# Side jobs of a streamed attention layer dealt out anew over the eight units of a step

## The edit

Each side job keeps its work; its place in the step changes, and the waits that guard bank 2 follow the new order. On PE, q and k are projected in quarters of two matmuls each (before: halves of four), v after them and not before; z's transposes are in the step that uses them and not in the step before; the two halves of the back projection are in `7B` and the next step's `0A` (before: `6B` and `7B`). On DVE and ACT the same jobs move to other units, and two small ACT jobs go behind the unit's exponentials. Two jobs of layer 0 (`y_finish`, `y_shift`) move by a step.

```diff
     def z_turn(t):
         e.wait_ge(s["zb_set"], T0 + t + 1)
-        if t >= 2:
-            e.wait_ge(s["qt_ev"], T0 + t - 1)
-        elif t == 1:
-            e.wait_ge(s["v_ev"], T0 + 1)
+        if t >= 6:
+            e.wait_ge(s["ht_ev"], T0 + t - 5)
+        elif t >= 1:
+            e.wait_ge(s["v_ev"], T0 + t)
...
     def v(t, part):
         if part == 0:
+            if t >= 3:
+                e.wait_ge(s["ot_ev"], T0 + t - 2)
+            elif t >= 1:
+                e.wait_ge(s["qt_ev"], T0 + t)
+        ins = project(t, 2, bank(k, 2), range(4 * part, 4 * part + 4))
...
+    def qk(t, i):
+
+        if i == 0:
             if t == 0:
                 e.wait_ge(s["wf_in"], 16 * (l + 1))
...
+        j = i // 4
+        ins = project(t, j, wide[:, j * 512:(j + 1) * 512], range(2 * (i % 4), 2 * (i % 4) + 2))
+        if i % 4 == 3:
             ins.then_inc(s["qk_mm"], 1)
...
     def qk_turn(t):
         e.wait_ge(s["tok_set"], T0 + t + 1)
-        if t >= 2:
-            e.wait_ge(s["ot_ev"], T0 + t - 1)
+        if t + 1 < NT:
+            e.wait_ge(s["zt_ev"], T0 + t + 2)
         else:
-            e.wait_ge(s["v_ev"], T0 + t + 2)
+            e.wait_ge(s["ht_ev"], T0 + t - 4)
...
     def side(a, slot):
-        if is_tile(a + 2):
-            if slot in ("0A", "0B"):
-                v(a + 2, int(slot == "0B"))
-            elif slot in ("1A", "1B"):
-                qk(a + 2, 0, int(slot == "1B"))
-            elif slot in ("2B", "3A"):
-                qk(a + 2, 1, int(slot == "3A"))
-        if slot == "2A" and is_tile(a - 1):
+        if slot == "0A" and is_tile(a - 2):
+            out_project(a - 2, 1)
+        elif slot == "2B" and is_tile(a + 1):
+            qk_turn(a + 1)
+        elif slot == "4B" and is_tile(a - 1):
             o_turn(a - 1)
-        elif slot == "4A" and is_tile(a + 1):
-            qk_turn(a + 1)
-        elif slot == "6A" and is_tile(a + 3):
-            z_turn(a + 3)
-        elif slot in ("6B", "7B") and is_tile(a - 1):
-            out_project(a - 1, int(slot == "7B"))
         elif slot == "7A" and is_tile(a - 3):
             h_turn(a - 3)
+        elif slot == "7B" and is_tile(a - 1):
+            out_project(a - 1, 0)
+        if is_tile(a + 2):
+            if slot == "1A":
+                z_turn(a + 2)
+            for i in {"2A": (0, 1), "2B": (2,), "3A": (3, 4), "3B": (5, 6), "4A": (7,)}.get(slot, ()):
+                qk(a + 2, i)
+            if slot in ("5B", "6A"):
+                v(a + 2, int(slot == "6A"))
...
     weigh(127)
+    out_project(NT - 2, 1)
...
-            if h == 0:
-                if is_tile(a - 2):
-                    residual(a - 2)
-                if is_tile(a - 1):
-                    o_norm(a - 1)
-            elif h == 1 and is_tile(a - 3):
+            if h == 0 and is_tile(a - 1):
+                o_norm(a - 1)
+            elif h == 1 and is_tile(a - 2):
+                residual(a - 2)
+            elif h == 2 and is_tile(a - 3):
                 l_stats(a - 3)
...
-            elif h == 3 and is_tile(a - 3):
+            elif h == 4 and is_tile(a - 3):
                 l_norm(a - 3)
-            elif h == 4 and is_tile(a + 2):
+            elif h == 5 and is_tile(a + 2):
                 squares(a + 2)
-            elif h == 5 and is_tile(a + 2):
+            elif h == 6 and is_tile(a + 2):
                 qk_norm(a + 2)
-            elif h == 6 and is_tile(a + 2):
-                sines(a + 2)
...
+            elif h == 7:
+                if is_tile(a + 2):
+                    sines(a + 2)
...
             if h == 1 and is_tile(a + 2):
+                z_evict(a + 2)
...
+            elif h == 3 and is_tile(a + 1):
+                qk_evict(a + 1)
+            elif h == 4 and is_tile(a + 2):
+                square(a + 2)
+            elif h == 5 and is_tile(a - 1):
+                o_evict(a - 1)
+            elif h == 6 and is_tile(a + 2):
                 v_evict(a + 2)
-                if l == 0 and a < 0:
-                    y_rstd(16 + 2 * a)
-                    y_rstd(17 + 2 * a)
-            elif h == 2:
-                if is_tile(a - 1):
-                    o_evict(a - 1)
-                if is_tile(a - 3):
-                    l_rstd(a - 3)
-            elif h == 3 and is_tile(a + 2):
-                square(a + 2)
-            elif h == 4 and is_tile(a + 1):
-                qk_evict(a + 1)
-            elif h == 5 and is_tile(a + 2):
-                r_norm(a + 2)
-            elif h == 6 and is_tile(a + 3):
-                z_evict(a + 3)
             elif h == 7 and is_tile(a - 3):
                 h_evict(a - 3)
             if is_tile(a) and u + 2 < 128:
                 weights(u + 2)
+            if h == 3 and is_tile(a - 3):
+                l_rstd(a - 3)
+            elif h == 5 and is_tile(a + 2):
+                r_norm(a + 2)
```

More of the change, by code:

```diff
@@ L898, in z_turn, with project @@
         ins.then_inc(s["zt_mm"], 1)
-    def project(t, j, out, part):
-        for kk in range(4 * part, 4 * part + 4):
+    def project(t, j, out, kks):
+        for kk in kks:
             lo = 1 if kk < 4 else 0
@@ L908, in v @@
         if part == 0:
+            if t >= 3:
[3 more added lines that the diff above has]
+        ins = project(t, 2, bank(k, 2), range(4 * part, 4 * part + 4))
+        if part:
+            ins.then_inc(s["v_mm"], 1)
+    def qk(t, i):
+        if i == 0:
             if t == 0:
                 e.wait_ge(s["wf_in"], 16 * (l + 1))
[L911 to L919, removed]
             e.wait_ge(s["zt_ev"], T0 + t + 1)
@@ L927, in qk @@
                 e.wait_ge(s["d_set"], T0 + t - 3)
-        ins = project(t, j, wide[:, j * 512:(j + 1) * 512], part)
-        if part:
+        j = i // 4
+        ins = project(t, j, wide[:, j * 512:(j + 1) * 512], range(2 * (i % 4), 2 * (i % 4) + 2))
+        if i % 4 == 3:
             ins.then_inc(s["qk_mm"], 1)
@@ L933, in o_turn @@
         e.wait_ge(s["on_set"], T0 + t + 1)
-        if t + 3 < NT:
-            e.wait_ge(s["v_ev"], T0 + t + 4)
+        if t + 2 < NT:
+            e.wait_ge(s["qt_ev"], T0 + t + 3)
         else:
@@ L968, in h_turn @@
         e.wait_ge(s["l_set"], T0 + t + 1)
[L969 to L972, removed]
+        if t + 5 < NT:
+            e.wait_ge(s["v_ev"], T0 + t + 6)
         elif t + 3 < NT:
@@ L1195, in t_vector @@
                 y_finish(13)
-            elif h == 3 and is_tile(a - 3):
+            elif h == 4 and is_tile(a - 3):
                 l_norm(a - 3)
-            elif h == 4 and is_tile(a + 2):
+            elif h == 5 and is_tile(a + 2):
                 squares(a + 2)
-            elif h == 5 and is_tile(a + 2):
+            elif h == 6 and is_tile(a + 2):
                 qk_norm(a + 2)
-            elif h == 6 and is_tile(a + 2):
-                sines(a + 2)
-            elif h == 7 and l == 0 and -2 <= a <= 0:
-                if a == -2:
+            elif h == 7:
+                if is_tile(a + 2):
+                    sines(a + 2)
+                if l == 0 and a == -2:
                     y_stats(14)
                     y_stats(15)
-                y_finish((12, 14, 15)[a + 2])
+                    y_finish(12)
+                elif l == 0 and a in (0, 1):
+                    y_finish(14 + a)
             if is_tile(a) and u + 2 < 128:
@@ L1295, in t_scalar @@
             if h == 1 and is_tile(a + 2):
-                v_evict(a + 2)
-                if l == 0 and a < 0:
-                    y_rstd(16 + 2 * a)
-                    y_rstd(17 + 2 * a)
-            elif h == 2:
-                if is_tile(a - 1):
-                    o_evict(a - 1)
-                if is_tile(a - 3):
-                    l_rstd(a - 3)
-            elif h == 3 and is_tile(a + 2):
-                square(a + 2)
-            elif h == 4 and is_tile(a + 1):
-                qk_evict(a + 1)
-            elif h == 5 and is_tile(a + 2):
-                r_norm(a + 2)
-            elif h == 6 and is_tile(a + 3):
-                z_evict(a + 3)
+                z_evict(a + 2)
+            elif h == 2 and l == 0 and a in (-2, -1):
+                y_rstd(16 + 2 * a)
+                y_rstd(17 + 2 * a)
+            elif h == 3 and is_tile(a + 1):
[5 more added lines that the diff above has]
+            elif h == 6 and is_tile(a + 2):
+                v_evict(a + 2)
             elif h == 7 and is_tile(a - 3):
@@ L1384, in t_gpsimd @@
             e.wait_ge(s["tab_set"], 2 * (a + 4))
-        if l == 0 and a in (0, 1):
-            y_shift(e, k, 12 + 2 * a)
-            y_shift(e, k, 13 + 2 * a)
+        if l == 0 and a in (0, 2):
+            y_shift(e, k, 12 + a)
+            y_shift(e, k, 13 + a)
         if a == NT - 2:
```

## What the kernel has to compute

```python
def _layer(x, ...):                       # called twice (DEPTH = 2)
    h = shift_token(x)                    # upper half of the width taken from the token before
    q, k, v = split(h @ wqkv, 3)          # 8 heads of 64
    q = l2norm(q) * qs;  k = l2norm(k) * ksc
    q, k = rotary_xpos(q, k)
    o = local_attention(q, k, v)          # windows of 512, causal, softmax
    x = x + o @ wo
    h = layernorm(shift_token(x)) * lg + lb
    a, g = split(h @ w1 + b1, 2)
    return x + (a * gelu(g)) @ w2 + b2
```

## Where the time went without the edit

| what | before |
|---|---|
| time, median of 3 (lowest to highest) | 2383.32 us (2382.88 to 2384.83) |
| profiled execution: own time, span of its slowest core | 2382.22 us, 2380.7 us |
| spans of the cores | 2366.1 to 2380.7 us |
| PE busy, share | 2121.9 us, 89% |
| DVE busy, share | 1192.3 us, 50% |
| ACT busy, share | 947.8 us, 40% |
| POOL busy, share | 764.9 us, 32% |
| 880 to 940 us (layer 0's stream) | PE 47.66 us, DVE 46.19 us, granted clock 0.89 |
| 1820 to 1880 us (layer 1's stream) | PE 45.94 us, DVE 49.33 us, granted clock 0.91 |

### Its profile

How to read it: one execution, slowest core, us unless ns; L and a number is a source line. 1 busy time by engine, 2 the same in 40 slices (tenths; PEclk the granted TensorE clock), 3 DMA queues, 4 the chain that set the end, 5 groups by cost and what they waited for, 6 DMA issues and landing times.

```text
span 2380.7 us, 38426 instructions; the slowest of 8 cores (2366.1 to 2380.7 us)
## 1 busy us (share of the span) xinstructions
PE 2121.9 (89%) x12720; PEld 1003.4 (42%) x12720; DVE 1192.3 (50%) x1690; ACT 947.8 (40%) x1625; POOL 764.9 (32%) x601
## 2 busy tenths in 40 slices
PE   4999999999996778879999999967878799999998
PEld 2443223233233455554444444434555444444443
DVE  3414777777766777874221112147778742211236
ACT  2413776666753565553210111045555532101121
POOL 1000134445555455542510310124444325103111
PEclk9999999999997999989999999979889899999999
DMA  9604301110124300013860345200000139503449
GB/s 214 175 1 101 68 1 36 36 36 36 37 68 127 100 13 15 12 40 67 139 105 1 59 75 101 47 25 15 12 14 14 40 65 146 98 1 62 80 139 308
DMA packets 53403, 162.32 MB, mean 68 GB/s; under 512 B 6016, under 2 KB 6784, under 8 KB 52704
## 3 DMA queue, kind: packets, MB, share of 16 engines
q0 software_dynamic: 30560, 90.19, 21.4%
q1 hardware_dynamic: 20352, 61.29, 7.9%
q10 hardware_dynamic: 2304, 8.39, 0.9%
HBM read 199.70 MB, written 25.17 MB: 94 GB/s over the span
## 4 chain that ended last, share of the span: by engine, by line
PE 75%; DVE 10%; issue 7%; DMA 5%; ACT 3%; DVEq 0%; POOL 0%; ACTq 0%; SPq 0%; POOLq 0%
PE psum L1615 25%; PE psum L1635 10%; PE psum L572 9%; PE psum L903 6%; PE psum L559 5%; PE psum L464 5%; PE psum L962 3%; PE psum L361 2%; PE psum L579 2%; PE psum L1047 2%; PE psum L1005 2%; DVE wst L629 2%; DMA sf<-scr_s 2%; DVE nm L1118 1%; DMA w<-wv_a 1%
## 5 line engine op out<-in xcount | busy, mean ns | idle before, releaser
L1615 PE MATMUL psum<-h2T,w1b 128*128 128x512 bf16 x2752 | 596.6, 379 | 3.7 <-DVE z L1754 3.1
L1615 PEld LDWEIGHTS psum<-h2T,w1b 128*128 128x128 bf16 x2752 | 268.5, 98 | 327.0 <-issue 5.6
L629 DVE TENSOR_SCALAR wst<-psum 128x1024 bf16<-128x1024 f32 x256 | 310.9, 1223 | 96.2 <-PE psum L559 96.1
L1687 ACT ACTIVATE gel<-psum,b1g 128x512 f32<-128x512 f32 (+1 forms) x176 | 111.3, 683 | 608.9 <-PE psum L1615 608.8
L692 ACT ACTIVATE wst<-psum 128x1024 bf16<-128x1024 f32 x256 | 258.2, 1021 | 142.9 <-PE psum L559 142.9
L1237 ACT ACTIVATE attn<-psum,nm 128x640 bf16<-128x640 f32 (+4 forms) x256 | 185.9, 726 | 247.3 <-DVE nm L1118 244.0
L572 PE MATMUL psum<-wst,va 128*128 128x512 bf16 x1024 | 269.0, 382 | 12.0 <-DVE us L636 8.5
L1741 DVE SCALAR_TENSOR_TENSOR h4a<-psum,b1a,gel 128x512 bf16<-128x512 f32 x136 | 96.0, 747 | 362.2 <-ACT gel L1687 361.8
L1635 PE MATMUL psum<-w2b,h4a 128*128 128x512 bf16 x1088 | 240.3, 380 | 0.0
L1005 PE MATMUL psum<-kz,qr 128*128 128x128 bf16 (+1 forms) x752 | 161.2, 263 | 78.6 <-DVE atT L1111 78.1
L1491 POOL DMA_DIRECT2D w1b<-w_f x88 | 48.5, 552 | 535.3 <-PE psum L1615 530.6
(11 more groups left out here) (119 smaller groups left out, 2722.2 us busy)
## 6 DMA issues: line engine op xcount, KB each, us to landing
w1b<-w_f POOLq DMA_DIRECT2D x84, 512.0 KB, 5.4
w2b<-w_f POOLq DMA_DIRECT2D x22, 512.0 KB, 9.3
xr<-x SPq DMA_DIRECT2D x16, 512.0 KB, 6.9
scr_xn<-xr ACTq DMA_DIRECT2D x16, 512.0 KB, 5.4
yx<-scr_xn SPq DMA_DIRECT2D x16, 512.0 KB, 3.4
scr_s<-yx SPq DMA_DIRECT2D x16, 512.0 KB, 2.6
z<-scr_xn SPq DMA_DIRECT2D x16, 512.0 KB, 7.5
xf<-x POOLq DMA_DIRECT2D x16, 512.0 KB, 7.1
```

The lines of the kernel that those rows point to most:

```text
L629: e.tensor_scalar(ws[:, i % 4, :], bank(k, 2 * (ring_item(i) % 3), 2), 0.0, None, ALU.max).then_inc(s["ev_dve"], 1)
L1615: ins = e.matmul(pair[:, nch * 512:(nch + 1) * 512], w[:, kk, ag * 128:(ag + 1) * 128], h2T[:, kk, half * 1024 + nch * 512:half * 1024 + ( ...
```

## Expected

Prediction: in the streams PE and DVE, neither full, wait for each other in turn. Gains of 45 us (full steps) and 6 us (twelve others), less 8 us at the starts, net 43 us: 2340 us, range 2306 to 2374 us.

## On the chip

Change in run time: +1.4%.

The kernel after takes 2417.24 us (median of 4 runs, 2416.20 to 2418.75) beside 2383.95 us for the kernel before: ratio 1.014, 95% interval 1.0123 to 1.0158, or 33 us more where 43 us less were forecast.

What follows compares the result with a forecast made beforehand.

Steps and rivals of the forecast that it cites:

- DVE's two waits for PE: Full steps, units 6 and 7: idle 0.94 and 1.31 us would go, 20 x 2.25 = 45 us gained.
- the root of q's and k's norms: Full step: DVE's 1.22 us wait for ACT stays, as this root still follows the exponentials, which follow DVE's maximum.
- come out of a lull at the low clock: PE in units 6 and 7: no heap of low-speed work after a lull, so 2.25 us a step go.
- The step that was read: One full step between normalisations of q and k, 1802.33 to 1825.63: 23.3 us, DVE idle 3.47 us in three waits.
- q and k of the second tile wait behind the first tile's turn: Each stream's start: 13 matmuls at 0.26 to 0.46 us come first, some 4 us a layer, 8 us lost.
- bank 2's hand-overs: Bank 2's new hand-overs, 1 us each, cost 3 us a step against 2.25: 2406 us; slower by over 0.2%, chance 0.12.

## Review

### Why the prediction was wrong

The main cause of the slowdown is two placements in the change that have nothing to do with dealing PE's work out evenly, and that hide a gain which is there. The kernel after took 2417.2 us against 2384.0 (ratio 1.014). With the LayerNorm's reciprocal root put one unit earlier on ACT, ahead of unit 2's exponentials and not behind unit 3's, the new order took 2378.0 us. With the finishing and shifting of layer 0's last two y tiles (`y_finish`, `y_shift`) put back by a step, it took 2402.0 us. With both it took 2362.2 us, 1% less than the kernel before in the same job (2384.9 us). By the ratios to that kernel the root is worth 41 us and the y tail 17, together 57, more than the 33 lost.

**That DVE's two waits for PE go, 0.94 + 1.31 = 2.25 us in each of 20 full steps, 45 us.** This step failed. A full step of layer 0 went from 22.0 to 22.2 us. Counted over all full steps of both layers and all cores, DVE idles for this long in a step (us):

| what DVE waits for, full step | before | after | both mended |
|---|---|---|---|
| PE | 2.65 | 2.57 | 1.79 |
| the LayerNorm's root on ACT | 0.00 | 1.24 | 0.00 |
| the root of q's and k's norms on ACT | 1.24 | 0.26 | 0.66 |

The prediction saw that the root of q's and k's norms follows the exponentials as before. It did not ask the same of the other small ACT job that the change moves, the LayerNorm's root. That one had stood ahead of a unit's exponentials. Behind them it makes DVE wait 36.5 us in 30 times on core 3, where it had been 4.0 us in 4, and DVE's unit 4 takes 3.86 us for some 2.1 us of work. In the old order, where nothing else was touched, moving the root behind unit 2's exponentials alone cost 24 us.

**That PE would no longer come out of a lull at the low clock.** This came true only once DVE's new wait was gone. In the kernel after, that wait left PE idle for 1.82 us, and of the matmuls that followed four took 1.89 us, the granted clock over 60 us windows of the full steps being 0.89 to 0.94. With both placements mended, the lull at that place is 0.72 us, the four matmuls take 1.03 us, the clock is 1.00 in the same windows, and a full step takes 20.5 us.

**The size of the gain.** Even then 22.0 - 20.5 = 1.5 us a step, some 30 us for 20 steps, were there and not 45. The step that was read took 23.3 us; the mean of the full steps was 22.0. Its two waits of 2.25 us, both in unit 7, are 1.25 us in the mean step, and others for PE remain or came anew, so that only 2.65 - 1.79 = 0.86 us went. The other 0.58 us came from a wait that the prediction took to stay, the one for the root of q's and k's norms: 1.24 us fell to 0.66.

**What the sum left out: two jobs of layer 0 that move by a step.** The description of the change says that they move, and the prediction never followed them. POOL shifts y tiles 14 and 15 in step 2 and not 1, 21.6 us later. SyncE's program has their stores ahead of eight loads of z and of the first LayerNorm's `sh`, so `sh` went out at 813.16 us and not 788.96, DVE stood still for 16.31 us, and everything behind it in its program with it. When only these jobs were put back, 17 us came back.

**That q and k of the second tile wait behind the first tile's turn, 4 us a layer.** The term is right: PE waited 3.3 us in layer 0 and 3.7 in layer 1 for POOL's rotated first tile, and not at all before. In layer 1 the time from the last addition of layer 0's MLP to the first maximum went from 29.0 to 32.5 us (median of the cores). In layer 0 it does not lengthen the start, where DVE no longer finishes y tile 14 (some 3 us). The sum missed the other end: half of tile 14's back projection now comes behind the last attention unit, and that tile's addition ends 8.2 us behind the last maximum of layer 0 instead of 4.5, and 8.4 instead of 4.9 in layer 1.

**That bank 2's hand-overs are the strongest way to a slower kernel, 2406 us.** The time came near that, by another way. The wait of v for the output's eviction is real, 28.4 us in 26 times on PE, but with the root moved ahead it is still 26.0 us, and the time is some 40 us lower. It does not account for the loss.

Three things stay open. How much of the last 0.85 us wait for the output's eviction could be had was not tried; nor was the root ahead of unit 3's exponentials alone. And layer 0's step from tile 1 takes 21.5 us with both mended against 18.2 before, which no run took apart.

### What to carry to other kernels

When side jobs are dealt out anew over engines that work in program order, look for each moved job, however small, at what now stands ahead of it and what that waits for: 0.5 us of work, placed behind operations of its engine that it did not need, cost some 40 us of 2417. Follow also the jobs that seem outside the change to the last queue that they feed: a store delayed by a step on one engine held an unrelated load behind it in the DMA issuer's program. And read a step's length from the mean of many, not from one.

### What the runs showed of the hardware

The wait removed and the time won differ. With the LayerNorm's root alone moved ahead, DVE's waits for it fell by 36.5 - 3.9 = 32.6 us on core 3, and the time by some 40 us. In a full step (all cores, both layers) DVE's waits for PE fell too, from 2.57 to 1.75 us, while its wait for the root of q's and k's norms rose from 0.26 to 0.67. The granted clock of the full steps rose with it, from 0.94 to 0.99; the same root moved behind the exponentials in the old order took it from 0.91 to 0.88. How much of the time is the clock's own was not measured. The windows of core 3 after the change (stretch, us; then busy us and count of PE, PEld, DVE, ACT, POOL; granted clock, DMA share, GB/s):
```profile
880.00:940.00 60.00, 48.66 (x481) 31.88 (x482) 48.54 (x86) 34.64 (x76) 33.36 (x28) 0.89 0.04 12
...
1760.00:1820.00 60.00, 50.15 (x503) 32.99 (x504) 48.90 (x87) 34.38 (x76) 30.56 (x23) 0.91 0.04 12
```
and with both mended:
```profile
880.00:940.00 60.00, 49.05 (x540) 32.80 (x541) 51.46 (x91) 38.77 (x87) 33.80 (x30) 1.00 0.04 14
...
1760.00:1820.00 60.00, 49.86 (x536) 32.54 (x537) 51.37 (x91) 39.71 (x87) 32.34 (x24) 1.00 0.05 15
```
PE's busy time is nearly the same, with more matmuls in it and the clock at its upper level (2.4 GHz) throughout these windows, although PE still idles in every step. What differs in the records ahead of the slow matmuls is the lull, 1.82 us and then 0.72 us. In four such windows of full steps (880 to 1000 and 1700 to 1820 us) PE's longest single idle time was 1.88 us before, 1.82 us after and 1.40 us with both mended; the clock fell to its lower level in each window of the first two and in none of the third. So a wait on DVE had a second price on PE.

The load of `sh` for one tile, 254 KB, was issued at 813.16 us behind eight z loads of 512 KB, and DVE's statistics began at 829.05, 15.9 us later. The Trainium skill ("DMA: Bandwidth & Descriptors", Queues, rings and completion order) says that on each DMA engine the descriptors of a ring are consumed in ring order; the trace agrees as far as it shows that the load issued last also came late.
